# Two shared distance matrices, and keys and values from split fp32r parts, in a decoder layer's cross attention

## What was changed

- The 16 bias planes become two distance matrices, one for each half of the heads. The queries of head h (h counted within its half) are divided by that head's slope, their bias too, and the exponential's scale is multiplied by it. One load brings both matrices.
- The keys and values of batch 0 are made as before. For batches 1 to 3, the context and the weights are split into two fp32r parts: ScalarE writes the high part, GpSimd the rest, and TensorE makes three fp32r products in place of one fp32 product. The weights are split once, the context once a batch into one buffer.
- The context load of batch 3 waits for the split of batch 1 and no longer for its matmuls.
- All step lists, the order of the loads and the table of banks are new. The near products stay on GpSimd as they were.

```diff
-            def load_alibi(j):
-                const(f"alibi{j}", alibi_sb[:, STRIPS * j:STRIPS * (j + 1), :],
-                      alibi[:, STRIPS * j:STRIPS * (j + 1), :])
+            def load_alibi():
+                const("alibi", alibi_sb[:], alibi)
...
             def load_ctx(b):
 
-                since(sp, s["kx_mm"], (b - 1) * HALF)
-                since(sp, s["vx_mm"], (b - 1) * NC)
+                if b == 2:
+                    sp.wait_ge(s["kx_mm"], HALF)
+                    sp.wait_ge(s["vx_mm"], NC)
+                elif b == 3:
+                    sp.wait_ge(s["ctx_hi"], 1)
+                    sp.wait_ge(s["ctx_lo"], 1)
                 sp.dma_start(ctxT[b % 2][:], ctx_turned[b]).then_inc(ctx_loaded[b % 2], 16)
...
-                (load_columns,), (load_causal,), (load_queries,), (load_keys,), (load_xT, 1), (load_ctx, 0),
-                (load_kv,), (load_steps,), (load_ctx, 1), (load_x, 0), (load_slopes,), (load_x, 1), (load_bias_rows,),
-                (load_outs,), (load_x, 2), (load_alibi, 0), (load_x, 3), (spread_keys, 0), (load_cross,),
-                (load_alibi, 1), (load_near,), (load_ctx, 2), (load_alibi, 2), (spread_keys, 1), (load_alibi, 3),
-                (stage_weights, 0), (load_ctx, 3), (spread_keys, 2), (stage_weights, 1), (stage_weights, 2),
-                (stage_weights, 3), (spread_keys, 3), (store, 0), (store, 1), (store, 2), (store, 3),
+                (load_columns,), (load_queries,), (load_steps,), (load_keys,), (load_xT, 1), (load_causal,),
+                (load_x, 0), (load_bias_rows,), (load_kv,), (load_ctx, 0), (load_ctx, 1), (load_slopes,), (load_outs,),
+                (load_x, 1), (load_cross,), (spread_keys, 0), (load_x, 2), (load_alibi,), (spread_keys, 1),
+                (load_ctx, 2), (load_near,), (load_x, 3), (load_ctx, 3), (stage_weights, 0), (stage_weights, 1),
+                (spread_keys, 2), (stage_weights, 2), (stage_weights, 3), (spread_keys, 3), (store, 0), (store, 1),
+                (store, 2), (store, 3),
...
+            def context_in(b):
+
+                if b == 0:
+                    awaited(pe, "kv")
+                    pe.wait_ge(ctx_loaded[0], 16)
+                else:
+                    pe.wait_ge(s["ctx_lo"], b)
+                if b == 1:
+                    pe.wait_ge(s["kv_lo"], 1)
+
             def keys_cross(b, m):
...
-                contracted(dst[:, 0:KEYS], lambda g: xwkv[:, g, m * P:(m + 1) * P], lambda g: ctxT[b % 2][:, g, :])\
-                    .then_inc(s["kx_mm"], 1)
+                if b == 0:
+                    mm = contracted(dst[:, 0:EVEN_KEYS], lambda g: xwkv[:, g, m * P:(m + 1) * P],
+                                    lambda g: ctxT[0][:, g, :])
+                else:
+                    mm = split_products(dst[:, 0:EVEN_KEYS], lambda t, g: xwkv_parts[t][:, g, m * P:(m + 1) * P],
+                                        lambda t, g: ctx_parts[t][:, g, :])
+                mm.then_inc(s["kx_mm"], 1)
...
+            def context_parts(b):
+
+                act.wait_ge(ctx_loaded[b % 2], (b // 2 + 1) * 16)
+                if b > 1:
+                    act.wait_ge(s["kx_mm"], b * HALF)
+                    act.wait_ge(s["vx_mm"], b * NC)
+                    act.wait_ge(s["ctx_lo"], b - 1)
+                copied(ctx_parts[0][:], ctxT[b % 2][:]).then_inc(s["ctx_hi"], 1)
...
-                                     scale=SCALE).then_inc(s["probs_x_sb"], 1)
+                                     scale=SCALE * slope(head_of(j, r) % (HEADS // HALF)))\
+                    .then_inc(s["probs_x_sb"], 1)
...
-                    in1=alibi_sb[:, STRIPS * j + r, :], scale=-1.0, scalar=TOP, op0=ALU.add, op1=ALU.min,
+                    in1=alibi_sb[:, m, :], scale=-1.0, scalar=TOP, op0=ALU.add, op1=ALU.min,
...
+            def kv_parts():
+                pool.wait_ge(s["kv_hi"], 1)
+                nc.gpsimd.tensor_tensor(xwkv_parts[1][:], xwkv[:], xwkv_parts[0][:].bitcast(F32), ALU.subtract)\
+                    .then_inc(s["kv_lo"], 1)
+
+            def context_parts(b):
+
+                pool.wait_ge(s["ctx_hi"], b)
+                nc.gpsimd.tensor_tensor(ctx_parts[1][:], ctxT[b % 2][:], ctx_parts[0][:].bitcast(F32), ALU.subtract)\
+                    .then_inc(s["ctx_lo"], 1)
```

More of the change, by code:

```diff
@@ L90 @@
-    ("wo_s", 2): 1, ("wo_s", 3): 2, ("wo_x", 0): 5, ("wo_x", 1): 0, ("wo_x", 2): 7, ("wo_x", 3): 4, ("x1T", 0): 6,
-    ("x1T", 1): 5, ("x1T", 2): 5, ("x1T", 3): 5, ("x2T", 0): 1, ("x2T", 1): 2, ("x2T", 2): 7, ("x2T", 3): 4,
+    ("atr_s", 0): 1, ("atr_s", 1): 0, ("atr_s", 2): 5, ("atr_s", 3): 1, ("atr_x", 0): 4, ("atr_x", 1): 5,
+    ("atr_x", 2): 0, ("atr_x", 3): 5, ("ks", 0): 6, ("ks", 1): 6, ("kx", 0, 0): 5, ("kx", 0, 1): 4,
+    ("kx", 1, 0): 2, ("kx", 1, 1): 5, ("kx", 2, 0): 2, ("kx", 2, 1): 5, ("kx", 3, 0): 2, ("kx", 3, 1): 1,
@@ new lines @@
+    ("lat", 0): 4, ("lat", 1): 0, ("logits", 0): 2, ("logits", 1): 3, ("logits", 2): 6, ("logits", 3): 1,
+    ("lows", 0, 0): 0, ("lows", 0, 1): 1, ("lows", 1, 0): 6, ("lows", 1, 1): 6, ("lows", 2, 0): 0,
+    ("lows", 2, 1): 3, ("lows", 3, 0): 2, ("lows", 3, 1): 5, ("moe", 0, 0): 0, ("moe", 0, 1): 1, ("moe", 0, 2): 0,
+    ("moe", 0, 3): 3, ("moe", 1, 0): 2, ("moe", 1, 1): 3, ("moe", 1, 2): 0, ("moe", 1, 3): 1, ("moe", 2, 0): 7,
+    ("moe", 2, 1): 6, ("moe", 2, 2): 4, ("moe", 2, 3): 5, ("moe", 3, 0): 7, ("moe", 3, 1): 1, ("moe", 3, 2): 5,
@@ L92 @@
+    ("moe", 3, 3): 1, ("ot", 0): 3, ("ot", 1): 3, ("ot", 2): 6, ("ot", 3): 4, ("otr_s", 0): 7, ("otr_s", 1): 0,
+    ("otr_s", 2): 3, ("otr_s", 3): 7, ("otr_x", 0): 0, ("otr_x", 1): 2, ("otr_x", 2): 6, ("otr_x", 3): 7,
[35 rows of a table added]
+    ("wo_s", 2): 6, ("wo_s", 3): 5, ("wo_x", 0): 2, ("wo_x", 1): 1, ("wo_x", 2): 2, ("wo_x", 3): 7, ("x1T", 0): 6,
+    ("x1T", 1): 7, ("x1T", 2): 0, ("x1T", 3): 5, ("x2T", 0): 6, ("x2T", 1): 3, ("x2T", 2): 1, ("x2T", 3): 1,
 }
 TAKEN_SELF = "vvaavaavavaavaav"
-CONSTANTS = ("columns", "queries", "keys", "causal", "kv", "outs", "cross", "bias_rows", "steps", "slopes", "near", "alibi0", "alibi1", "alibi2",
-             "alibi3")
+CONSTANTS = ("columns", "queries", "keys", "causal", "kv", "outs", "cross", "bias_rows", "steps", "slopes", "near", "alibi")
@@ L126, in decoder_kernel @@
         wkd = wkd.rearrange("p (g l) -> p g l", l=LATENT2)
-        alibi_sb = sb("alibi_sb", [T, HEADS, KEYS])
+        alibi_sb = sb("alibi_sb", [T, HALF, KEYS])
+        xbq_slopes = sb("xbq_slopes", [P, 2 * HALF])
         steps_sb = sb("steps_sb", [P, PAST])
@@ L138, in decoder_kernel @@
         xwkv = sb("xwkv", [P, HALF, 2 * C])
+        xwkv_parts = split("xwkv_parts", [P, HALF, 2 * C])
         with ExitStack() as early:
@@ L170, in decoder_kernel @@
         x1T = sb("x1T", [P, HALF, T])
-        ctxT = [sb(f"ctxT{p}", [P, HALF, KEYS]) for p in range(2)]
+        ctxT = [sb(f"ctxT{p}", [P, HALF, EVEN_KEYS]) for p in range(2)]
+        ctx_parts = split("ctx_parts", [P, HALF, EVEN_KEYS])
         q_x = [sb(f"q_x{b}", [P, 2, HALF, T]) for b in range(nb)]
@@ L285, in place, with head_of @@
             return j // 2, STRIP * r, j % 2
+        def head_of(j, r):
+            return HEADS // HALF * (j // 2) + 2 * r + j % 2
         @block.sync
@@ L673, in _ @@
-                (router, 3), (experts_pair, 2, 2), (experts_pair, 2, 3), (experts_pair, 3, 0), (experts_pair, 3, 1),
-                (experts_pair, 3, 2), (experts_pair, 3, 3),
+                (keys_self, 1), (queries_self, 1), (values_self, 1), (turned_self, 0, 0), (scores_self, 1),
+                (turned_self, 0, 1), (turned_self, 0, 2), (keys_cross, 0, 0), (turned_self, 0, 3), (keys_cross, 0, 1),
+                (values_cross, 0, 0), (turned_self, 1, 0), (weighted_self, 0), (scores_self, 2), (turned_self, 1, 1),
@@ new lines, in _ @@
+                (turned_self, 1, 2), (out_self_turned, 0), (values_cross, 0, 1), (turned_self, 1, 3),
+                (att_self_turned, 0), (values_cross, 0, 2), (out_self, 0), (keys_cross, 1, 0), (weighted_self, 1),
+                (turned_self, 2, 0), (keys_cross, 1, 1), (out_self_turned, 1), (x1_turned, 0), (scores_self, 3),
+                (turned_self, 2, 1), (att_self_turned, 1), (values_cross, 1, 0), (turned_self, 2, 2),
+                (queries_cross, 0), (turned_self, 2, 3), (values_self, 2), (out_self, 1), (values_cross, 1, 1),
@@ new lines, in _ @@
+                (turned_self, 3, 0), (weighted_self, 2), (scores_cross, 0, 0), (values_cross, 1, 2),
+                (turned_self, 3, 1), (out_self_turned, 2), (scores_cross, 0, 1), (x1_turned, 1), (turned_self, 3, 2),
+                (turned_self, 3, 3), (queries_cross, 1), (scores_cross, 0, 2), (scores_cross, 0, 3),
+                (att_self_turned, 2), (values_self, 3), (keys_cross, 2, 0), (lows_turned, 0, 0), (scores_cross, 1, 0),
+                (weighted_self, 3), (out_self, 2), (scores_turned, 0, 0), (scores_cross, 1, 1), (keys_cross, 2, 1),
@@ new lines, in _ @@
```

(148 more changed lines are left out.)

161 lines of the change are left out of this document (22 added, 139 removed), and 70 rows, old and new, of the table BANKS.

## The program it belongs to

```python
# x: (32, 112, 256), ctx: (32, 375, 256), 16 heads of 16
x = layernorm(x + self_attention(x))            # latent keys/values, causal
q = (x @ Wq + bq); k, v = split(ctx @ Wkv + bkv)  # cross attention
rel  = abs(arange(375)[None, :] - arange(112)[:, None] - (375 - 112))
bias = -slopes[:, None, None] * rel             # slopes[h] = 2 ** (-8 * (h + 1) / 16)
attn = softmax(einsum('bhqd,bhkd->bhqk', q, k) / 4 + bias)
x = layernorm(x + einsum('bhqk,bhkd->bhqd', attn, v).reshape(...) @ Wo + bo)
x = layernorm(x + moe(x))                       # router over 8 experts, best 2
```

## The kernel as it stood

| what | value |
|---|---|
| time, median of 3 runs | 151.39 us (150.86 to 152.04) |
| the profiled execution's own time | 150.57 us |
| its span, slowest of 8 cores (core 1) | 148.7 us (all: 143.7 to 148.7) |
| TensorE busy | 135.4 us, 91% |
| VectorE busy | 102.0 us, 69% |
| GpSimd busy | 84.9 us, 57% |
| ScalarE busy | 76.3 us, 51% |
| bytes moved | 12.95 MB in 6051 packets |
| bias planes | 4 transfers of 656.2 KB |
| mean granted TensorE clock | 0.964 on core 1, 0.986 on core 0 |

### One profiled run, no edit

How to read it: one execution, slowest core, us unless ns; L and a number is a source line. 1 busy time by engine, 2 the same in 40 slices (tenths; PEclk the granted TensorE clock), 3 DMA queues, 4 the chain that set the end, 5 groups by cost and what they waited for, 6 DMA issues and landing times. The chain is left out here.

```text
span 148.7 us, 4615 instructions; the slowest of 8 cores (143.7 to 148.7 us)
## 1 busy us (share of the span) xinstructions
PE 135.4 (91%) x1658; PEld 101.0 (68%) x1658; DVE 102.0 (69%) x444; ACT 76.3 (51%) x190; POOL 84.9 (57%) x119
## 2 busy tenths in 40 slices
PE   6999999999946999999999999999999999989940
PEld 2678788877823586777765777777777787757720
DVE  1037783858690478686789925499996777999992
ACT  3035998499620456756746468646344883121000
POOL 8504898566792305894189992786534646070221
PEclk9999889999995599999999999999999999999997
DMA  3999953599867200044340065100000000101011
GB/s 104 247 254 233 214 155 71 155 202 214 145 162 197 77 0 7 0 132 147 77 146 2 10 224 132 30 0 4 4 2 0 4 0 4 31 0 31 2 31 31
DMA packets 6051, 12.95 MB, mean 87 GB/s; under 512 B 1143, under 2 KB 3687, under 8 KB 6030
## 3 DMA queue, kind: packets, MB, share of 16 engines
q1 hardware_dynamic: 5886, 12.44, 32.9%
q10 hardware_dynamic: 144, 0.23, 0.6%
HBM read 10.67 MB, written 0.46 MB: 75 GB/s over the span
## 5 line engine op out<-in xcount | busy, mean ns | idle before, releaser
L967 DVE CUSTOM_DVE_ANT_0 lowered_x<-bank,alibi_sb 112x375 f32<-112x375 f32 x64 | 31.5, 544 | 12.7 <-issue 6.3
L805 ACT ACTIVATE probsT_x<-bank 128x336 f32<-128x336 f32 x64 | 24.4, 454 | 14.8 <-PE bank L576 13.8
L1195 POOL TENSOR_TENSOR probsT_x<-probsT_x,near_sb 119x448 f32<-119x448 f32 x16 | 18.2, 1142 | 12.9 <-ACT probsT_x L805 12.9
L1168 POOL TENSOR_TENSOR probs_s<-probs_s,nmax_s 112x448 f32<-112x448 f32 x16 | 14.6, 933 | 9.4 <-DVE nmax_s L909 9.4
L407 PE MATMUL bank<-ctxT,xwkv 128*128 128x375 f32 x32 | 14.0, 573 | 3.5 <-DMA ctxT<-in_ctx_turned_dram 3.5
L1143 POOL TENSOR_TENSOR rstd<-veps,minus_half 112x1 f32<-112x1 f32 x12 | 6.8, 569 | 16.0 <-DVE veps L939 16.0
L576 PE MATMUL bank<-q_strips,k_strips 32*128 32x112 f32 x384 | 15.0, 284 | 0.8 <-issue 0.2
L909 DVE CUSTOM_DVE_ANT_0 probs_s<-bank,causal_sb 112x112 f32<-112x112 f32 x64 | 13.1, 270 | 3.9 <-PE bank L470 3.2
L576 PEld LDWEIGHTS bank<-q_strips,k_strips 32*128 32x128 f32 x384 | 12.4, 186 | 4.6 <-issue 3.8
L414 PE MATMUL bank<-wexp_hi,x2T_lo 128*112 128x512 f32 x32 | 13.5, 422 | 0.0
L407 PE MATMUL bank<-xwkv,ctxT 128*128 128x256 f32 (+1 forms) x48 | 12.7, 390 | 0.0
(11 more groups left out here) (124 smaller groups left out, 295.7 us busy)
## 6 DMA issues: line engine op xcount, KB each, us to landing
alibi_sb<-in_alibi_dram SPq DMA_DIRECT2D x4, 656.2 KB, 10.5
w_stage<-in_w_staged_dram SPq DMA_DIRECT2D x4, 512.0 KB, 4.1
ctxT<-in_ctx_turned_dram SPq DMA_DIRECT2D x4, 375.0 KB, 9.4
k_strips<-k_x SPq DMA_DIRECT2D x32, 46.9 KB, 2.5
near_sb<-in_near_dram SPq DMA_DIRECT2D x1, 833.0 KB
xwkv<-in_w_kv_dram SPq DMA_DIRECT2D x1, 512.0 KB, 8.6
w_cross_sb<-in_w_cross_dram SPq DMA_DIRECT2D x1, 512.0 KB, 5.8
x_in<-in_x_dram SPq DMA_DIRECT2D x4, 112.0 KB, 10.4
```

The lines of the kernel that those rows point to most:

```text
L805: nc.scalar.activation(probsT_x[quad % 3][:, :, r * T:(r + 1) * T], held["st", b, j, r][:, 0:NC * T].rearrange("p (c t) -> p c t", t=T), A ...
L967: nc.vector.tensor_tensor_reduce(out=lowered_x[n % 3][:], in0=held["sx", b, j, r][0:T, 0:KEYS], in1=alibi_sb[:, STRIPS * j + r, :], scale= ...
L1168: nc.gpsimd.tensor_tensor(lowered, lowered, least, ALU.subtract).then_inc(s["lowered_s_sb"], 1)
L1195: nc.gpsimd.tensor_tensor(probs, probs, near_sb[:, STRIPS * j:STRIPS * (j + 1), :] .rearrange("p h t -> p (h t)"), ALU.mult).then_inc(s["n ...
```

## Forecast, written ahead of the run

TensorE was taken to bound the kernel where the change acts. From 151.4 us, less 3.5 (stop), 2.6 (clock) and 3 (matmuls), plus 2 (new waits), it predicted 144.3 us, range 141 to 148.5.

## On the chip

New time over old: 0.9569, so faster.

| | before | after |
|---|---|---|
| time, median | 151.71 us (4 runs, 150.86 to 152.36) | 145.43 us (4 runs, 144.52 to 147.30) |
| ratio after/before | | 0.9569, 95% interval 0.947 to 0.9667 |
| span of the slowest core, profiled | 148.7 us | 142.4 us |
| TensorE busy on that core | 135.4 us | 129.2 us |
| GpSimd, ScalarE busy | 84.9, 76.3 us | 92.7, 78.8 us |

The change made the kernel 4.3% faster, 6.3 us by the medians. Medians here are over all runs of a kernel, while ratios, and spans of cores averaged over runs, leave disturbed runs out; where the two disagree, the ratios decide.

The account below looks back on a forecast made before the run.

Parts of the forecast that it names:

- a stop and a low clock that go away: TensorE's stop for a context queued with bias planes, and the low clock around it: 6.1 us gained with 2.3 MB removed.
- cheaper matmuls: Three fp32r products replacing one fp32 on 18 value and 12 key matmuls: 4.6 us saved, counted as 3 for weight loads.
- 2 us given back to new waits: Splits on GpSimd and ScalarE must fit between the matmuls of successive batches; 2 us lost, spread over the changed order.
- The 3.5 us wait: TensorE stands for a context load sharing its queue with bias planes; context should land in time, gaining 3.5 us.
- The 2.6 us of the clock: Six microseconds around the context stop, clock granted 0.56; staying at its upper level returns 0.44 of 6.0 us.
- The way to slower that the prediction named: GpSimd's splits arrive late, TensorE waits 2 to 3 us for each of three contexts, clock falls: about 153 us; slower 0.06.

## Review

### Why the prediction was right, and which of its terms were off

The prediction was 144.3 us, from a stop and a low clock that go away (6.1 us), cheaper matmuls (3 us), and 2 us given back to new waits. The kernel took 145.43 us against 151.71, inside the range, with the direction right. Taken apart by runs, the first term measured 4.6 us by the medians (4.5 by the ratios), the matmuls 2.5 (3.4), and what the new order takes back 0.7 (1.3). So the first gain was put too high by 1.5 us and the cost by about 1, and part of the closeness is luck: these errors have opposite signs.

The main cause was right: the bytes of the bias planes. They stood with the contexts in one queue, and TensorE, the bound engine, had to stand for what came late. With the two distance matrices alone, in the old order and with fp32 matmuls, the kernel took 147.2 us against 151.8 (ratio 0.9705, 0.9573 to 0.9837), most of the 6.3 us. With the same kernel and the missing 2.3 MB loaded again into a tile that nothing reads, it took 151.1, and its slowest core stood 6.6 us for the context; the median core's span went from 141.8 back to 147.6 us. Moving the context ahead among the same bytes did not help: with all planes kept and the context loaded ahead of a group of them, the kernel took 152.0 us (ratio 0.9908, 0.9791 to 1.0025) and TensorE stood 4.1 us behind the copies that spread the keys. Whether an order with those copies moved ahead too would do without taking bytes away was not tried.

The size of this term was 6.1 us and it measured 4.6. The 3.5 us wait and the 0.56 clock were read from the slowest core of one execution. For the same context the other cores waited 0 to 2.5 us, and when the stop goes, the slowest is another core: with the matrices alone six cores ended at 140.5 to 141.2 us, but two at 143.4 and 144.8, held by GpSimd waiting over 2 us for the bias rows. Averaged over the runs, the median core fell by 5.0 us (146.8 to 141.8), the slowest by 4.8 (149.5 to 144.7). The context was not the only thing that came late. Three cores of the kernel before that never waited for it (2, 5 and 6) stood 2.2, 3.3 and 1.6 us at a transpose of the self-attention, with no releaser in the profile. With the matrices alone no core stands there, and with the unread bytes three do (1.6 to 3.0 us).

The 2.6 us of the clock came out right by a working that was not. It took 0.44 of a window of 6.0 us, but TensorE was busy for only 4.03 us of it, and the rest was the stop already counted. The trace has the clock at 0.50 from 46 to 51 us, with TensorE busy throughout: at half speed that is 2.5 us lost, one of these five microseconds outside the window. A further dip had no term: on that core the clock was 0.90, 0.81 and 0.95 from 14 to 16, 16 to 20 and 20 to 24 us, by an estimate from these numbers 1.2 us. The profile of the changed kernel has no such dip on any core; that the change took it away is not shown.

That the matmuls from parts save 3 us is not borne out on TensorE. With fp32 products put back into the changed kernel, the kernel took 147.9 us, 2.5 more by the medians and 3.4 by the ratios, but the median core took 143.4 us against 141.7, and all fifteen groups of one core added up give 1.8 us. The step that failed is the spacing. The new side was read from a long run of expert matmuls, 0.23 us for 512 columns, and that rate holds inside a group: 0.12 us at 256 columns. But each group is only six long, and its first member takes 0.21 us to the next. The prediction did take 1.6 of its 4.6 us off for weight loads; the trace takes off 2.8. The fp32 side was also read a little too dear, from a value group of 0.96 us where the nine average 0.92. A value group in fact fell from 0.92 to 0.80 us on average, a key group from 1.32 to 1.20, which is 0.06 us for each fp32 matmul where the prediction had 0.13 and 0.19. The Trainium skill, "TensorE: Matmul & The Clock Gate", section "Back-to-back issue gap", gives N/2.4 + 2.5 ns for an isolated matmul at the upper clock; for 256 columns an estimate from it is 109 ns. The trace is near it inside a group, with 0.12 us, and does not follow it at the first member.

The 2 us given back were about right in size and wrong in place. With the new order and fp32 products the median core takes 143.4 us, and with the matrices alone 141.8, so the rest of the change costs it 1.6 us before the cheaper matmuls pay. The prediction laid this to the splits having to fit between batches. No cost of the splits was measured: with fp32 products and no splits at all the ratio to the kernel before was 0.981, with the splits still made 0.9793, and the median core was at 143.6 and 143.4 us. What came in their place is TensorE waiting 1.0 to 2.3 us on six of eight cores for the self-attention key weights at the start, and 1.2 us on all cores for VectorE's expert sums. In the first 12 us of the slowest core TensorE is busy 8.1 us, where before it was 10.5. The new list of loads puts another table ahead of those weights; that this is the reason for the first wait is argued and was not tried.

The way to slower that the prediction named exists, though it was met in other step lists than those of the change. With both parts of the change in the old lists the kernel took 154.7 us (ratio 1.0191, 1.0055 to 1.0326), and the prediction had given this way 153. It had three waits of 2 to 3 us; here there was one, of 4.2, for a rest that GpSimd's list held back behind five other operations. The Trainium skill, "TensorE: Matmul & The Clock Gate", section "Architectural detail: the array is 16× 32×32, not 1× 128×128", says that ScalarE and VectorE take instructions strictly in order and each core of GpSimd does too; the trace agrees, as the split began 4.4 us after its input was ready (43.68 to 48.05 us) with GpSimd busy throughout.

So the parts add up like this. By the medians the matrices alone give 4.6 us, the new order with the splits and fp32 products takes 0.7 of it back (147.2 to 147.9), and the fp32r products give 2.5; the intervals of neighbouring steps overlap. On the median core it is 5.0 us gained, 1.6 lost and 1.7 gained, so that the whole change leaves it where the matrices alone had it (141.7 and 141.8 us). The last 1.8 us of the kernel's time are on the slowest core only: its span falls from 144.7 to 142.9 us on average. The intervals of the ratios of these two overlap (0.9573 to 0.9837 and 0.947 to 0.9667), so that part is likely and not proved.

### What to carry to other kernels

Where one queue carries tables and the next batch's inputs, price a table by what stands behind it: taking bytes away paid here (4.6 us), and moving one load to the front only moved the stop. Read the waits of all cores, since the metric is the slowest one, and removing its stop hands the end to another. Count a stop and the low clock behind it from the time in which the engine was busy, so that the stop is not counted twice. Work that fits into an engine's idle time is free only if its place in the ordered list lets it run when its input is ready.

### What was not expected of the hardware

- The slowest core ends well after the median one in every version, and fewer bytes alone did not draw the cores together. Averaged over the runs the distance is 2.7 us in the kernel before (149.5 and 146.8), 2.8 with the matrices alone (144.7 and 141.8), 1.6 with the unread bytes (149.2 and 147.6) and 1.2 in the changed kernel (142.9 and 141.7).
- A split group of six fp32r matmuls costs about 0.1 us more than its steady spacing of 0.12 us (256 columns) or 0.17 (376). On one core the fp32 groups take 8.30 and 7.91 us; at the steady spacing the new ones would take 9 x 0.72 and 6 x 1.02 us, which saves 3.6, and 1.8 were left.
- The clock fell by very different amounts after similar stops. In the kernel before, core 2 stood 2.2 us before 38.2 us and was granted 1.00 all the way from 36 to 50 us; core 4 stood 2.5 us and was granted 0.72 between 44 and 50 us, core 1 stood 3.5 us and was granted 0.56 there. With the matrices alone core 0 stood 2.0 us and was granted 0.63 in four microseconds behind it. Part of the loss is thus not in the wait but behind it, and it differs from core to core.
- In the kernel before the clock was also 0.81 from 16 to 20 us on five cores (0, 1, 2, 3 and 6) and 0.82 on core 7, where TensorE was busy for at least 3.84 of the 4 us. On core 7 it stayed between 0.81 and 0.85 until 32 us, an estimated 2.8 us lost. No run shows what brought it about.
